# Three accumulators for the scatter-adds of a mixture-of-experts layer, and a fourth shared-expert block behind the tiles

## The edit

A third accumulator is allocated, is zeroed span by span in stage A, and takes every third scatter-add of a round of eight tiles (0, 1, 2, 0, 1, 2, 0, 1). Each sum at the end reads three accumulators and makes two additions. `LATE` goes from 3 to 4: stage B has four blocks, and four stand behind the tiles. Their buffers, bank choice and loads are adjusted.

```diff
-LATE = 3
+LATE = 4
+ACCS = 3
+ACC_OF = (0, 1, 2, 0, 1, 2, 0, 1)
...
-    acc_d = [nc.dram_tensor(f"acc{n}_d", [T + P, D], F32) for n in range(2)]
+    acc_d = [nc.dram_tensor(f"acc{n}_d", [T + P, D], F32) for n in range(ACCS)]
...
             def pad_regions(i):
...
+                sp.dma_start(acc_d[2][bass.ds(i * (T // NSPAN), T // NSPAN), :].rearrange("(t p) d -> p t d", p=P),
+                             bc(zeros[:], 1, T // NSPAN // P)).then_inc(zeroed, 16)
...
+        EARLY = [(n // 2, n % 2) for n in range(NBLK - LATE)]
         hs_last = [xp1[:].rearrange("p t r -> p (t r)")[:, 0:SP_TOK] for xp1 in g["route"]["xp"][1]]
-        hs_last.append(xs[0][:, 0, :])
+        hs_last.append(xs[EARLY[-1][1]][:, 0, :])
...
             store(0, 1)
-            load_after(2, 0)
-            store(1, 0)
...
-            load_after(2, 1)
+            load_after(2, 0)
...
-                i, s = blocks[-2]
+                i, s = blocks[1]
                 sp.wait_ge(y_ready[s], FREE + i)
...
                 def load_sums(k):
-                    for n, dst in enumerate((s0, s1)):
+                    for n, dst in enumerate((s0, s1, s2)):
                         sp.dma_start(dst[k], rows_of(acc_d[n], k)).then_inc(sums_loaded[k % SUMS], 16)
...
                 for k in range(2):
                     load_sums(k)
-                i, s = blocks[-1]
...
+                load_block(*blocks[-2])
                 for k in range(2, SUMS):
                     load_sums(k)
-                for k in range(SUMS, NBLK):
+                store_sum(0)
+                load_sums(SUMS)
+                load_block(*blocks[-1])
+                for k in range(SUMS + 1, NBLK):
...
-                        if not (first and s < 2):
-                            apart(pool, added[(s - 2) % SLOTS], 16 * held(*off(r, s, -2)) + 16, passed)
+                        gap = next(n for n in range(1, UNROLL) if ACC_OF[(s - n) % UNROLL] == ACC_OF[s])
+                        if not (first and s < gap):
+                            apart(pool, added[(s - gap) % SLOTS], 16 * held(*off(r, s, -gap)) + 16, passed)
                         apart(pool, ye_made[s % 2], use(r, s) + 1, passed)
                         pool.indirect_dma_start(
-                            acc_d[s % 2][:, :],
+                            acc_d[ACC_OF[s]][:, :],
...
                 def add_accs(k):
-                    dve.wait_ge(sums_loaded[k % SUMS], 32 * (k // SUMS) + 32)
-                    return nc.vector.tensor_tensor(s0[k], s0[k], s1[k], ALU.add)
+                    dve.wait_ge(sums_loaded[k % SUMS], 16 * ACCS * (k // SUMS + 1))
+                    nc.vector.tensor_tensor(s0[k], s0[k], s1[k], ALU.add).then_inc(accs_added, 1)
+                    dve.wait_ge(accs_added, k + 1 + max(0, k - (NBLK - LATE)))
+                    return nc.vector.tensor_tensor(s0[k], s0[k], s2[k], ALU.add)
...
                 for n in range(3):
                     hidden(0, n)
+                whole_sum(0)
                 hidden(1, 0)
-                whole_sum(0)
                 whole_sum(1)
                 hidden(1, 1)
                 whole_sum(2)
                 hidden(1, 2)
                 whole_sum(3)
-                hidden(2, 0)
-                whole_sum(4)
+                for n in range(3):
+                    hidden(2, n)
                 late_sum(0)
-                hidden(2, 1)
-                hidden(2, 2)
+                hidden(3, 0)
                 late_sum(1)
+                hidden(3, 1)
+                hidden(3, 2)
                 late_sum(2)
+                late_sum(3)
```

More of the change, by code:

```diff
@@ L446, in _ @@
             sp.wait_ge(consts_made, 1)
-            for n in range(2):
+            for n in range(ACCS):
                 sp.dma_start(acc_d[n][T:T + P, :], zeros[:]).then_inc(zeroed, 16)
@@ L463, in _ @@
             sp.wait_ge(gu_loaded, 16 * 4 * NSPAN)
-            sp.wait_ge(zeroed, 48)
+            sp.wait_ge(zeroed, 16 * (ACCS + 1 + NSPAN))
             sp.wait_ge(g["padded"], 16 * (NSPAN + 1))
@@ L1190, in phase_b @@
         FT = [(0, P), (P, P), (2 * P, MS - 2 * P)]
-        EARLY = [(n // 2, n % 2) for n in range(NBLK - LATE)]
         R = g["route"]
@@ L1456, in phase_c, with swap @@
         token = [sb(f"token{s}", [P, 1], U32, own) for s in range(UNROLL)]
+        def swap(q):
+            return (q + blocks[0][1]) % 2
         room = wgu[:].rearrange("p e k c -> p (e k c)")
@@ L1467, in phase_c @@
         s0, s1 = ([piece(4 * D).rearrange("p (t d) -> p t d", t=4) for _ in range(NBLK)] for _ in range(2))
+        s2 = [wd[:].rearrange("p e k d -> p (e k d)")[:, 4 * D * k:4 * D * (k + 1)].rearrange("p (t d) -> p t d", t=4)
+              for k in range(NBLK)]
         sig = [piece(SP_TOK) for _ in range(2)]
-        hs = [[piece(SP_TOK) for _ in FT] for _ in blocks]
+        hs = [[piece(SP_TOK) for _ in FT] for _ in blocks[:-1]]
+        after_sums = wd[:].rearrange("p e k d -> p (e k d)")[:, 4 * D * NBLK:]
+        hs.append([after_sums[:, n * SP_TOK:(n + 1) * SP_TOK] for n in range(len(FT))])
         added = sems("added", SLOTS)
@@ L1546, in store_sum, with load_block @@
                               .then_inc(so_stored, 16)
+                def load_block(i, s):
+                    sp.wait_ge(gate_ready[s], 3 * (i - 1) + s + 2)
+                    sp.dma_start(xs[s][:], x2nT_d[:, :, (2 * i + s) * SP_TOK:(2 * i + s + 1) * SP_TOK])\
+                      .then_inc(xs_loaded[s], 16)
                 for k in range(2):
                     load_sums(k)
-                i, s = blocks[-1]
-                sp.wait_ge(gate_ready[s], 3 * (i - 1) + s + 2)
-                sp.dma_start(xs[s][:], x2nT_d[:, :, (2 * i + s) * SP_TOK:(2 * i + s + 1) * SP_TOK])\
-                  .then_inc(xs_loaded[s], 16)
+                load_block(*blocks[-2])
                 for k in range(2, SUMS):
                     load_sums(k)
-                for k in range(SUMS, NBLK):
+                store_sum(0)
+                load_sums(SUMS)
+                load_block(*blocks[-1])
+                for k in range(SUMS + 1, NBLK):
                     store_sum(k - SUMS)
@@ L1618, in _ @@
                         act.wait_ge(gate_ready[q], 3 * i + (3 * s + n) // 2 + 1)
-                        nc.scalar.activation(sig[q][0:fn, :], pb[0:fn, 2 * (1 - q), :], ACT.Sigmoid)\
+                        nc.scalar.activation(sig[q][0:fn, :], pb[0:fn, 2 * swap(q), :], ACT.Sigmoid)\
                           .then_inc(sig_made[q], 1)
@@ L1673, in hidden @@
                     dve.wait_ge(sig_made[q], turn)
-                    nc.vector.tensor_tensor(sig[q][0:fn, :], pb[0:fn, 2 * (1 - q), :], sig[q][0:fn, :], ALU.mult)\
+                    nc.vector.tensor_tensor(sig[q][0:fn, :], pb[0:fn, 2 * swap(q), :], sig[q][0:fn, :], ALU.mult)\
                       .then_inc(sgu_made[q], 1)
                     dve.wait_ge(sgu_made[q], turn)
-                    nc.vector.tensor_tensor(hs[m][n][0:fn, :], pb[0:fn, 2 * (1 - q) + 1, :], sig[q][0:fn, :], ALU.mult)\
+                    nc.vector.tensor_tensor(hs[m][n][0:fn, :], pb[0:fn, 2 * swap(q) + 1, :], sig[q][0:fn, :], ALU.mult)\
                       .then_inc(hs_made[q], 1)
                 def add_accs(k):
-                    dve.wait_ge(sums_loaded[k % SUMS], 32 * (k // SUMS) + 32)
-                    return nc.vector.tensor_tensor(s0[k], s0[k], s1[k], ALU.add)
+                    dve.wait_ge(sums_loaded[k % SUMS], 16 * ACCS * (k // SUMS + 1))
+                    nc.vector.tensor_tensor(s0[k], s0[k], s1[k], ALU.add).then_inc(accs_added, 1)
+                    dve.wait_ge(accs_added, k + 1 + max(0, k - (NBLK - LATE)))
+                    return nc.vector.tensor_tensor(s0[k], s0[k], s2[k], ALU.add)
                 def whole_sum(k):
@@ L1690, in late_sum @@
                     add_accs(k).then_inc(accs_added, 1)
-                    dve.wait_ge(accs_added, m + 1)
+                    dve.wait_ge(accs_added, NBLK - LATE + 2 * m + 2)
                     for half in range(2):
@@ L1776, in late_gate_up @@
                                 pe.wait_ge(h_made[p], NT // 2)
-                    for w, bank in ((shg, 2 * (1 - q)), (shu, 2 * (1 - q) + 1)):
+                    for w, bank in ((shg, 2 * swap(q)), (shu, 2 * swap(q) + 1)):
                         for k in range(KD):
```

## The program it belongs to

```python
scores = sigmoid(xf @ w_router)
topk_idx = top6(group_limited(scores + corr_bias))     # 4 of 8 groups of 4 experts, then 6 experts
combine = scatter(take(scores, topk_idx))              # T x E, zero where not chosen
g = einsum('th,ehm->etm', xf, gate_w)
u = einsum('th,ehm->etm', xf, up_w)
eo = einsum('etm,emh->eth', silu(g) * u, down_w)
routed = einsum('te,eth->th', combine, eo)
shared = (silu(xf @ sh_gate_w) * (xf @ sh_up_w)) @ sh_down_w
out = x + routed + shared
```

## Where the time went without the edit

| | before |
|---|---|
| time, median of 3 | 1063.98 us (1063.04 to 1065.75) |
| the profiled execution's own time / span | 1066.11 / 1064.0 us |
| TensorE (PE) busy | 1020.8 us, 96% of the span |
| VectorE (DVE) busy | 570.8 us, 54% |
| ScalarE (ACT) busy | 390.6 us, 37% |
| GpSimd (POOL) busy | 542.7 us, 51% |
| scatter-adds, L1576 | 224, 349.3 us of GpSimd |
| granted TensorE clock, mean | 0.992 of full speed |
| device memory | 75.44 MB read, 76.01 MB written |

### Profiler output for the unedited kernel

How to read it: one execution, slowest core, us unless ns; L and a number is a source line. 1 busy time by engine, 2 the same in 40 slices (tenths; PEclk the granted TensorE clock), 3 DMA queues, 4 the chain that set the end, 5 groups by cost and what they waited for, 6 DMA issues and landing times.

```text
span 1064.0 us, 24317 instructions
## 1 busy us (share of the span) xinstructions
PE 1020.8 (96%) x6148; PEld 688.9 (65%) x6149; DVE 570.8 (54%) x1860; ACT 390.6 (37%) x1018; POOL 542.7 (51%) x448
## 2 busy tenths in 40 slices
PE   7999999999999779999999999999999999999997
PEld 7777776777767535566666666666666666666544
DVE  3557666676675745334454555445455554454436
ACT  3344545445455120123433333333333343333310
POOL 2000736437365457316666666666566666666620
PEclk9999999999999889999999999999999999999999
DMA  8222737447364558937777767777667767767679
GB/s 239 72 79 76 224 115 208 129 142 225 116 183 126 167 156 257 241 95 115 117 121 120 122 116 118 120 120 118 113 115 121 121 117 118 118 117 118 95 187 332
DMA packets 147457, 151.93 MB, mean 143 GB/s; under 512 B 15360, under 2 KB 139232, under 8 KB 147424
## 3 DMA queue, kind: packets, MB, share of 16 engines
q0 software_dynamic: 41472, 54.65, 31.7%
q1 hardware_dynamic: 98624, 89.95, 29.6%
q10 hardware_dynamic: 7328, 6.90, 2.6%
HBM read 75.44 MB, written 76.01 MB: 142 GB/s over the span
## 4 chain that ended last, share of the span: by engine, by line
PE 36%; DMA 13%; issue 4%; DVE 1%; POOL 1%; SPq 1%; POOLq 0%; ACT 0%; DVEq 0%
PE pb L1735 16%; DMA acc_d<-ye,token 12%; PE pb L1744 6%; PE pb L1749 4%; PE pb L1723 4%; PE pb L1779 3%; PE pb L1761 2%; PE pb L1794 1%; POOL acc_d L1576 1%; DMA wd<-in_L_ffn_down_w 1%; DMA xp<-rows_d 1%; PE pb L1834 0%; DVE hp L1645 0%; DVE hg L1641 0%; DVE ye L1629 0%
## 5 line engine op out<-in xcount | busy, mean ns | idle before, releaser
L1576 POOL DMA_INDIRECT acc_d<-ye,token x224 | 349.3, 1559 | 234.3 <-DVE ye L1629 133.9
L257 POOL DMA_INDIRECT rows_d<-xp,slots x192 | 186.3, 970 | 233.7 <-issue 153.5
L1735 PE MATMUL pb<-wgu,xeT 128*128 x896 | 304.0, 461 | 0.0
L1735 PEld LDWEIGHTS pb<-wgu,xeT 128*128 128x128 f32 x896 | 153.3, 191 | 48.6 <-issue 0.3
L1590 ACT ACTIVATE xeT<-pb 128x256 f32<-128x256 f32 x224 | 86.1, 384 | 162.6 <-PE pb L1723 161.5
L1640 DVE COPY token<-xp 128x1 uint32<-128x1 uint32 x224 | 34.1, 152 | 198.8 <-ACT sg L1605 196.7
L1605 ACT ACTIVATE sg<-pb 128x177 f32<-128x177 f32 x224 | 71.7, 320 | 182.2 <-PE pb L1735 182.2
L1744 PE MATMUL pb<-wd,hT 128*128 x448 | 135.0, 383 | 0.0
L1629 DVE COPY ye<-pb 128x256 f32<-128x256 f32 x224 | 89.1, 420 | 73.4 <-DMA acc_d<-ye,token 64.6
L943 PE MATMUL pg<-xnT,wqk 128*128 128x256 f32 x512 | 118.0, 382 | 0.0
L1645 DVE SCALAR_TENSOR_TENSOR hp<-hg,sg,pb 128x176 f32<-128x176 f32 x336 | 103.1, 335 | 8.0
(11 more groups left out here) (214 smaller groups left out, 1160.3 us busy)
## 6 DMA issues: line engine op xcount, KB each, us to landing
xp<-rows_d SPq DMA_DIRECT2D x224, 128.5 KB
wgu<-acc_d SPq DMA_DIRECT2D x16, 512.0 KB, 8.1
wgu<-in_L_ffn_gate_w SPq DMA_DIRECT2D x16, 352.0 KB
wgu<-in_L_ffn_up_w SPq DMA_DIRECT2D x16, 352.0 KB
wd<-in_L_ffn_down_w SPq DMA_DIRECT2D x112, 48.0 KB
rows_d<-pad_row SPq DMA_DIRECT2D x8, 514.0 KB
xt<-in_L_attn_x SPq DMA_DIRECT2D x16, 256.0 KB, 3.4
xr<-in_L_attn_x SPq DMA_DIRECT2D x16, 256.0 KB, 4.0
```

Of the source, the lines that this page charges most:

```text
L257: pool.indirect_dma_start(R["rows_d"][:, :], bass.IndirectOffsetOnAxis(ap=R["slots"][:, p, b * ST + t, k:k + 1], axis=0), R["xp"][p][b][:, ...
L1576: pool.indirect_dma_start(acc_d[s % 2][:, :], bass.IndirectOffsetOnAxis(ap=token[s][:], axis=0), ye[z][:], None, compute_op=ALU.add).then_ ...
L1735: ins = nc.tensor.matmul(pb[:, 2 + p, 0:WIDE], xeT[p][:, k, :], wgu[:, bass.ds(e, 1), k, :].rearrange("p o c -> p (o c)"), start=(k == 0), ...
```

## A guess before measuring

TensorE was taken to bound the kernel before and after. The moved block adds 15.5 us to the tail, 5.5 return, 10 net; additions of about 1 us are offset by scatters landing sooner: 1073.5 us, range 1066 to 1080.

## On the chip

The kernel now needs 1.9% more time.

| | before | after |
|---|---|---|
| time, median of 4 runs each | 1064.27 us (1063.04 to 1065.75) | 1084.7 us (1082.16 to 1086.24) |
| profiled execution's own time / span | 1066.11 / 1064.0 us | 1085.84 / 1083.9 us |
| start of the first gate/up of the tiles | 464.05 us | 462.29 us |
| tile stage, from there to the first late gate/up | 543.5 us | 539.2 us |
| tail, from there to the end | 56.5 us | 82.4 us |

The change makes the kernel slower: the ratio is 1.0187, 95% interval 1.0168 to 1.0207. The forecast was slower too, at 1073.5 us with 1080 as its upper end; the time lies outside. The two profiled spans differ by 19.9 us. By stretches: the tiles start 1.8 us earlier, the tile stage is 4.3 us shorter, and the tail is 25.9 us longer.

The account below looks back on a forecast made before the run.

Parts of the forecast that it names:

- The last early block's first product would wait for the row scatters and hold TensorE: End of stage B: block (1, 1)'s first product waits until all row scatters land, its first row load leaving at 443.08.
- a matmul forecast for 443.7: Block (1, 1)'s third gate/up, ready at 433.5 but needing the first product's bank, would run at about 443.7 us.
- The tiles would start at 458.5 us: End of stage B: after the wait, gate/up and down products end at 458.5 against 464.05 before, returning 5.5 us.
- The tail grows by the block's 15.5 us and about 1 us of additions: Tail: the moved block adds 10.30 us of gate/up and 5.19 of down products; second additions add about 1 us.
- A third accumulator gives nothing in the tile stage: Tile stage: TensorE issues 80 matmuls in 48 us without idling, so scatter-add waits end off the path; no gain.
- The net: Whole kernel: 15.5 us added to the tail, 5.5 returned by earlier tiles, 10 us net loss; slower had chance 0.80.
- the earlier landing of scatters: Scatters landing 1 to 2 us sooner would take back the about 1 us of second additions and the little extra zeroing.

## Review

### Why the prediction was right in direction and wrong in size

The main cause: one more shared-expert block behind the tiles adds 15.5 us of TensorE work to the tail, and leaving it out ahead of the tiles lets them start only 1.8 us earlier, because the end of the stage before them is set by GpSimd's row scatters. That is shown from both sides. With the last span's 24 row scatters left out (its 512 tokens then get no routed experts), the changed kernel's tiles started at 449.69 in place of 462.29 us and it took 1071.47 us, 13.2 less; the same cut in the kernel before made no difference (1063.08 against 1063.82 us), since there TensorE's own work hid the scatters. The 7.7 us by which the changed kernel stayed slower even so lie in the tail, which took 82.1 us there and 56.5 us in the kernel before: more than the block's work. With four late blocks alone, on two accumulators, the kernel took 1082.54 us, 18.7 of the 20.4 us that the whole change cost.

The forecast was 1073.5 us, 9.5 us more than before; 1084.7 us were measured. Point by point:

- **The last early block's first product would wait for the row scatters and hold TensorE.** Right. TensorE stood 10.3 us, ahead of a matmul forecast for 443.7 that ran at 445.04 us.
- **The tiles would start at 458.5 us.** Too early by 3.8 us. They started at 462.29. 1.3 us are the later end of the wait; 2.3 us are the third gate/up at the low clock (1.2 GHz, half of the full clock), 5.76 us in place of 3.43. The sum had priced every matmul behind the wait at the length it has in a busy stretch. Nor would a free buffer for the product have returned the block: with that wait taken away TensorE stood 8.2 us at the end of the stage, for row loads that SyncE issues behind the scatters, and the tiles started at 458.6 us.
- **The tail grows by the block's 15.5 us and about 1 us of additions.** This is the term that failed most: the tail grew by 25.9 us, and the sum had neither waits nor a lower clock in it. 4.5 us are two waits of the down products: one for hidden tiles that VectorE makes behind sums still loading, one for the first late block's sum, which empties the bank that these products write to and which the new order puts behind a whole block's hidden tiles. 5.3 us are matmuls at the low clock behind three gaps of about 2 us. The block itself took its 15.5, and 0.6 us are small pieces. With four late blocks on two accumulators the tail was 20.4 us longer than before: the block, 1.2 us of new waiting, and 3.4 us at the low clock (8.80 and 7.13 us in place of 7.11 and 5.44). The other 5.5 us came only with the third accumulator, which adds loads and additions.
- **A third accumulator gives nothing in the tile stage.** Wrong, to the other side. The forecast read it from one window of 48 us, 614 to 662 us, in which TensorE was busy throughout. From its 21st tile on the kernel before keeps 48.0 us per 20 tiles up to 707 us, and loses time only behind that. From the 21st to the 224th tile the four traces with three accumulators take 486.3 to 486.4 us and the three with two take 487.4, 487.5 and 491.4 us, the last being the kernel before. GpSimd's waits for earlier scatter-adds fell from 62.8 to 2.8 us. So the third accumulator does give something, 1 to 5 us by these traces. The 4.3 us by which the whole stage was shorter (539.2 us in place of 543.5) rest on one trace of the kernel before, of an execution of 1066.11 us, above its median of 1064.27: with two accumulators the stage also took 541.6 us (four late blocks) and 538.2 us (row scatters cut).
- **The net.** Forecast +9.5 us. The later tile start adds 3.8, the larger tail 9.4, and the earlier landing of scatters, on which the forecast counted and which did not come, 1; the tile stage takes 4.3 back. That gives 19.4, and the measured spans differ by 19.9.

The third accumulator alone made the kernel slower as well, 1072.95 us: its tail was 12.1 us longer, with the loads of the sums as its chain. Both parts together cost less than their sum (20.4 us, against 9.1 and 18.7 alone); that the extra block's TensorE work covers part of the loading fits with it, but was not tested apart.

Of the clock, the records show two levels and nothing between them except as means over a stretch: at the end of the stage before the tiles, 0.50 of full speed from 440 to 449 us, where TensorE had idled since 434.8 and worked again from 445.04, and 1.00 from 450 us on. "TensorE: Matmul & The Clock Gate" in the Trainium skill (section "What's actually happening") says that a gate passes half or all of the pulses of a 2.4 GHz clock, by how busy the engine has been; the trace agrees in both levels. Of the wait for the scatters, GpSimd's last instruction ended at 437.55 us and the wait was released at 444.29. "DMA: Bandwidth & Descriptors" in the Trainium skill (section "Anatomy of one DMA") says that a transfer's semaphore fires only when its last byte has been confirmed in the target memory; the 6.7 us between those two rows agree with a wait that runs well beyond the issuing instruction.

What stays open: why gaps of about 2 us cost clock in the tail of the changed kernel and none in the kernel before. It is not the accident of one run: behind the first gap of the tail, 2.16 us long, 16 gate/up matmuls took 8.80 us in all four traces with four late blocks, and 7.1 us in all three with three. What in the schedule makes the difference was not tried.

### What to carry to other kernels

Moving work from one side of a stage to the other pays only if that side ends with this work: look for the next thing that its end waits for (here GpSimd's scatters and the loads behind them), and how soon behind the moved work that thing would end. A wait of the matmul engine is to be priced with the matmuls behind it, which may run at the lower clock (2.3 us behind the 10.3 us wait here), and a longer serial tail with its waits and not by its work alone. Before a buffer is multiplied to remove a wait, count the transfers that must read it back at the end.

### What the runs showed of the hardware

Gaps of 2 to 2.5 us in TensorE's work were followed by matmuls at a mean clock of 0.67 to 0.76 in three of four places of the changed kernel's tail, and by a clock of 1.00 in both places of the kernel before. The same 24 matmuls took 5.19 us at the full level and 7.11 us where part ran at the lower one. Transfers of sums and results in the tail ran at about 350 to 380 GB/s with a DMA share of 1.0 or more, and the tail was 12.1 us longer where a third accumulator alone made it load 4 MB more of sums.
